# Filling the tensor engine's planned gaps in the front block of a two-layer perceiver kernel with dense bf16 products

**Profile.** One profiled execution on the slowest core, in us unless ns is written; L12 is line 12 of the kernel. 1 busy time (PEld: TensorE's weight loads), 2 busy tenths in 40 slices (PEclk: granted clock), 3 DMA queues, 4 the chain that ended last, 5 costly groups with the idle time before them and its releaser, 6 DMA issues. The chain is left out here.

```text
span 231.3 us, 3938 instructions; the slowest of 8 cores (228.0 to 231.3 us)
## 1 busy us (share of the span) xinstructions
PE 183.3 (79%) x1375; PEld 140.3 (61%) x1377; DVE 139.9 (60%) x424; ACT 119.5 (52%) x315; POOL 34.5 (15%) x75
## 2 busy tenths in 40 slices
PE   6755577574832299989699999886899999999993
PEld 6333234132322299888433455664679999999993
DVE  1479677868662715973547677778679536744312
ACT  2522866848521323323339867862467744866550
POOL 6113000000020099700110000306101001000000
PEclk9985755555555559999999999999589999999999
DMA  5999999910000000000000000000000000000000
GB/s 113 268 340 326 324 322 337 323 49 0 0 1 0 1 0 3 0 0 3 0 0 4 0 3 4 0 3 0 0 0 3 1 0 4 0 26 0 0 3 23
DMA packets 2921, 14.37 MB, mean 62 GB/s; under 512 B 324, under 2 KB 1622, under 8 KB 2134
## 3 DMA queue, kind: packets, MB, share of 16 engines
q1 hardware_dynamic: 2486, 13.87, 19.1%
q10 hardware_dynamic: 416, 0.26, 0.4%
HBM read 13.86 MB, written 0.26 MB: 61 GB/s over the span
## 5 line engine op out<-in xcount | busy, mean ns | idle before, releaser
L1573 ACT ACTIVATE d_h<-d_bk,c_w 128x256 f32<-128x256 f32 x64 | 25.0, 474 | 17.7 <-PE d_bk L1469 17.7
L1485 PE MATMUL d_bk<-c_w,d_h 128*128 128x128 f32 x256 | 31.1, 275 | 0.0
L1485 PEld LDWEIGHTS d_bk<-c_w,d_h 128*128 128x128 f32 x256 | 30.0, 192 | 0.1
L1467 PE MATMUL d_bk<-d_fT_hi,c_w_hi 128*128 128x256 f32 x64 | 19.5, 304 | 0.0
L1730 DVE SCALAR_TENSOR_TENSOR c_x<-d_bk,d_comb,c_x 128x128 f32<-128x128 f32 x32 | 9.8, 346 | 15.6 <-PE d_bk L1485 15.6
L1507 ACT ACTIVATE d_prob<-d_bk,d_negtop 128x128 f32<-128x128 f32 x64 | 17.8, 383 | 2.0 <-PE d_bk L1348 1.6
L1468 PE MATMUL d_bk<-d_fT_lo,c_w_hi 128*128 128x256 f32 x64 | 17.9, 279 | 0.0
L1469 PE MATMUL d_bk<-d_fT_hi,c_w_lo 128*128 128x256 f32 x64 | 17.9, 279 | 0.0
L1638 DVE TENSOR_REDUCE d_negtop<-d_bk 128x4 f32<-128x512 f32 x16 | 10.6, 686 | 7.9 <-PE d_bk L1338 7.9
L518 PE MATMUL b_y<-b_h,c_w 128*128 128x256 f32 x12 | 7.3, 714 | 8.6 <-DVE b_h L754 8.6
L662 POOL TENSOR_TENSOR c_rstd<-c_ve,c_neghalf 128x2 f32<-128x2 f32 x6 | 4.2, 697 | 58.8 <-DVE c_ve L679 58.8
(11 more groups left out here) (276 smaller groups left out, 430.5 us busy)
## 6 DMA issues: line engine op xcount, KB each, us to landing
c_w<-ffn_w SPq DMA_DIRECT2D x2, 2048.0 KB, 21.2
c_gate<-ffn_gate SPq DMA_DIRECT2D x1, 2048.0 KB, 29.7
c_up<-ffn_up SPq DMA_DIRECT2D x1, 2048.0 KB, 35.5
c_down<-ffn_down SPq DMA_DIRECT2D x1, 2048.0 KB, 40.3
c_w<-pack SPq DMA_DIRECT2D x1, 1224.0 KB, 12.1
c_w<-pack SPq DMA_DIRECT2D x1, 594.0 KB, 9.9
c_ctx_t<-ctxT SPq DMA_DIRECT2D x2, 256.0 KB, 6.1
c_ctx_n<-ctx SPq DMA_DIRECT2D x1, 512.0 KB, 8.1
```

Of the source, the lines that this page charges most:

```text
L1467: nc.tensor.matmul(bank, chip.w1_hi[:, e, inner], fT_hi[:, i % 2, :], start=True, stop=False)
L1485: last = nc.tensor.matmul(answer_bank(i, t), h[:, i % 2, m, t * P:(t + 1) * P], chip.w2[:, e * M + m, :], start=(m == 0), stop=(m == M - 1))
L1573: nc.scalar.activation(h[:, i % 2, m, :], pair(bank_h[m // 2])[:, m % 2, :], ACT.Gelu, bias=chip.weight("b1")[:, e * M + m:e * M + m + 1]) ...
```

**Starting point.**

- device time, 3 runs: median 235.92 us (233.75 to 253.69)
- profiled execution, its own time: 233.09 us
- its span (slowest core, core 2): 231.3 us
- spans of the 8 cores: 228.0 to 231.3 us
- mean granted clock of the 8 cores: 0.827 to 0.858
- busy share of the span: PE 79%, DVE 60%, ACT 52%, POOL 15%
- last task of the front block on PE: starts at 70.89 us

**Computes.**

```python
x = x + softmax((ln(x) @ Wq.T + bq) @ (ctx @ Wk.T + bk).T / 32) @ ctx
h = ln(x)
for l in range(3):
    xc = conv4(h) + cb[l]
    r  = sigmoid(xc @ wr[l].T + rb[l])
    i  = sigmoid(xc @ wi[l].T + ib[l])
    a  = sigmoid(log_a[l]) ** (8 * r)
    b  = sqrt(max(1 - a * a, 1e-6)) * (i * xc)
    h  = rmsnorm(scan(a, b) @ wo[l].T) * norm_w[l]
x = x + rmsnorm(h) * norm_out
router = softmax(ln(x) @ gate_w.T)          # first expert layer follows
```

**Change tried.** TensorE's stream gets products that nobody reads. Ahead of each of its own tasks, except `a_x` and `a_k`, it issues as many 128x512 bf16 products on a tile of ones, into a PSUM bank of their own, as fit into eight tenths of the gap that the plan foresees there, with 0.22 us taken for one (`DUMMY`, a constant already in the source). GpSimd sets the tile, with one more memset, and TensorE waits for it once. Evaluated for this plan, the counts add up to 117 products; those of the second recurrent layer are gate1 3 (half 0), gate0 6 (half 1), y 9 and 5, mean 2 and 2, together 27. Nothing else of the order or the arithmetic changes.

```diff
     WARM = 10
+    FILL = 0.8
-    ORDER, _, _ = front_plan()
+    ORDER, GAPS, _ = front_plan()
+    PE_TASKS = [name for name, (engine, _, _, _) in front_order().items() if engine == "PE"]
...
+        warm = sb("warm", [P, 512], BF16)
...
-        bank_w = bank("w")
+        bank_w, bank_f = bank("w"), bank("f")
...
+            def fill(task):
+
+                for _ in range(int(FILL * GAPS[task] / DUMMY)):
+                    nc.tensor.matmul(bank_f[:], warm[:, 0:P], warm[:], start=True, stop=True)
+
...
+            pe.wait_ge(warmed, 1)
             for task in ORDER:
                 what, l, u = task
                 w = slice(l * D, (l + 1) * D)
                 rows = lambda t: chip.xn[:, TPH * u + t, :]
+                if task in PE_TASKS and what not in ("a_x", "a_k"):
+                    fill(task)
...
+            nc.gpsimd.memset(warm[:], 1.0).then_inc(warmed, 1)
```

More of the change, by code:

```diff
@@ L410, in stage_front @@
         tiles_in = lambda tile, u: tile[:, cols[u]].rearrange("p (t d) -> p t d", d=P)
-        made, zeroed, owned, const = (sem(n) for n in ("made", "zeroed", "owned", "const"))
+        made, zeroed, owned, const, warmed = (sem(n) for n in ("made", "zeroed", "owned", "const", "warmed"))
         aggr_ready, mv_ready, rstd_ready, xn_ready = (
```

**Forecast.** The front block was taken as bound by a chain of waiting engines at half clock. Three layers (5.4 to 7.2 us) plus transposes (0.75), less some 0.5, gave about 7 us gain: 228.5 us, range 224.5 to 233.5.

**Effect.** Change in run time: -3.2%.

| | before | after |
|---|---|---|
| device time, median of 4 runs | 234.83 us (233.35 to 253.69) | 227.09 us (226.59 to 236.71) |
| ratio, 95% interval | | 0.968 (0.9604 to 0.9757) |
| profiled execution, its own time | 233.09 us | 226.68 us |
| its span (slowest core) | 231.3 us | 225.0 us |
| mean granted clock of the 8 cores | 0.827 to 0.858 | 0.953 to 0.969 |

The kernel is faster by 3.2%, about 7.5 us (0.032 of 234.83; by the interval 5.7 to 9.3). The ratio leaves out the executions in which a whole die ran slow, such as the two highest times in the table.

What follows compares the result with a forecast made beforehand.

Steps and rivals of the forecast that it cites:

- No engine is full, so the length of each product on the chain counts: Front block: TensorE, ScalarE and VectorE wait for one another; a 128x256 float32 product takes 0.62 us at upper clock, 1.22 lower.
- Three layers at 1.8 to 2.4 us each and 0.75 us for transposes, 6.2 to 8.0 us: Front block: each layer saves three to four times 0.60 us on gates, `y` and `mean`; three transposes add 0.25 each.
- the 0.25 us counted for those transposes: Front block: saving claimed for each of three transposes, 0.75 us together; a pair takes 0.44 us at upper clock, 0.69 lower.
- Half a us off for stretches in which the clock falls or dummies delay a task: Some 0.5 us deducted from the 6.2 to 8.0 us front-block gain, leaving about 7 us.
- The busy share would be brought to that of a window that kept its clock: Front block: 117 products at 0.22 us, 25.7 us, fill TensorE's idle time; upper clock level expected for most of it.
- The way to the other side: Recurrent layers: clock stays 0.50, 27 dummies take 11.9 us against 5.6 idle; three layers grow some 19 us, about 254.
- The size: Whole kernel: 228.5 us predicted, range 224.5 to 233.5, gain about 7 us; chance of faster by over 2% 0.76.
- All of it lies on the path to the end: Front block: the whole 6.2 to 8.0 us saving counts, as the next stage needs the router of both halves.

**Why the prediction was right.**

The main cause of the measured 3.2% is the granted clock. With the extra products in place it is 1.00 (2.4 GHz) from the start to the end of the front block, where it had been 0.50 (1.2 GHz) for most of it, and each of TensorE's own 128x256 float32 products takes 0.59 to 0.70 us where it took 1.06 to 1.22. With the same 117 products cut from 512 columns to 16 the clock was 0.50 again from 36 us to the end of the front block, but for 3 to 4 us on one core, and the ratio to the kernel before was 0.9987 (0.9943 to 1.0031): the instructions alone are worth nothing. The Trainium skill, in "TensorE: Matmul & The Clock Gate", Part 1, says that the gate grants half the rate or the full rate, by how busy the engine has lately been. The trace agrees as far as the two levels go: windows of one us here show 0.50 and 1.00, with other values only where the level changes.

- *No engine is full, so the length of each product on the chain counts.* Right. VectorE and ScalarE were busy as long as before (139.9 and 139.6 us, 119.5 and 119.6), and yet the front block became shorter by what the products on the chain lost: in a layer `y` and `mean` lost 0.52 us each (1.22 to 0.70) and the two gates 0.52 and 0.47 (1.19 to 0.67, 1.06 to 0.59), together 2.03 us, and from `y` to `y` the layer lost 2.08.
- *Three layers at 1.8 to 2.4 us each and 0.75 us for transposes, 6.2 to 8.0 us.* Right in sum: 6.63 us from the first task of the recurrent part to the last router task on the slowest cores, 6.49 by the medians of the eight. From `y` to `y` the layers gave 1.89 and 2.08 us. The two ends were uneven: 0.57 us ahead of the first `y`, 2.09 us from the third `y` to the last router task. Ahead of the first `y` only the gates gain: from the first transposes of half 0 to its first gate it was 3.42 us and is 3.41, so the 0.25 us counted for those transposes did not come. The clock of the kernel before had come back there anyway, between 25 and 29 us, but TensorE had next to nothing to run in that time.
- *Half a us off for stretches in which the clock falls or dummies delay a task.* Neither was there. The clock was 1.00 on all eight cores from 0 to 66 us. With 51 products instead of 117 the step from `y` to `y` was 12.30 us against 12.31 where the clock was up, so the other 66 delay nothing.
- *The busy share would be brought to that of a window that kept its clock.* The conclusion held, the reason was too simple: the share alone does not tell the level. In the kernel before, 4.16 of 6 us busy went with 0.50; with 51 products 3.71 of 6 went with 1.00. At 0.50 each product lasts longer, so the same share is less work, and what went before may count as well; no run here separates the two.
- *The way to the other side: the clock stays at 0.50 and the dummies (the extra products) overrun, 254 us.* Wrong as a scenario, by a step that the prediction did not take: extra products that overrun leave TensorE without idle time, and wherever filling began at 0.50 the clock came up in such a stretch. With the first 44 products left out, filling began at 0.50, a gate of the slowest core came 0.58 us late, and 2.4 to 5.4 us after the start of the product ahead of the first filled gap the clock was at 1.00 on every core; that kernel took 0.9796 (0.9703 to 0.9889) of the time before.
- *The size.* 228.5 us was forecast, a gain of about 7; measured were 227.09 us and about 7.5 us (5.7 to 9.3) by the ratio, and 6.3 us between the spans of the slowest cores. The lowest times, 233.35 and 226.59 us, are 6.8 us apart; the difference between these figures is scatter that no trace here explains. The closeness owes something to luck, since the 0.5 us taken off was not needed and the first transposes gave nothing.
- *All of it lies on the path to the end.* Right. On core 6, which no late dip of the clock disturbs in either trace, the last router task starts at 64.09 us instead of 69.90 and the span is 221.7 instead of 228.0 us: 5.8 us of the 6.3 are there by the end of the front block, although this core entered the recurrent part 0.5 us later. The stages behind took 0.5 us less; why was not followed up.

**What to carry to other kernels.**

Where TensorE's own products are short, wait on other engines, and run at half its clock, dense products into a spare bank can buy the clock back. Here they cost the chain nothing at the upper level, where they ended before the next task was ready, and delayed a gate by 0.58 us or more where they began at the lower one. What to count is the products on the chain, each at its two measured lengths. Check that the low clock is really where the chain runs: a stretch at the upper level in which the engine idles saves nothing. Less filling may hold the clock on some cores and not on others, so read all of them. A cut test with the same instructions and few columns tells the clock from everything else that such a change brings.

**What the runs showed of the hardware.**

- An extra product costs 0.216 us when several run in a row at the upper level, though a single one shows as 0.38: nine of them took 2.11 us ((2.11 - 0.38) / 8). The Trainium skill, in "TensorE: Matmul & The Clock Gate", Part 1, gives 215.7 ns from start to start for 512 columns at the full rate. The trace agrees.
- All eight cores filled their gaps with products on a tile of ones, and the granted clock was 1.00. The Trainium skill, in "TensorE: Matmul & The Clock Gate", Part 1, tells of a limiter that takes a die to 13/16 of the clock once three of its cores run dense products, and says that operands of all ones do not trip it. At 13/16 the step of 0.216 us would be 0.27 us, an estimate. The trace agrees with the exception: neither the step nor the granted clock shows the limiter. From 170 to 200 us of the changed kernel, with its own data, TensorE was busy for 30.00 of 30 us on every core, at 1.00 too.
- When the filling stopped, the clock outlived it by 3.8 to 8.4 us, with some products in between. When filling began at 0.50, the clock was back 2.4 to 5.4 us after the start of the product ahead of the first filled gap, with hardly any idle time since. Both spreads are those of the eight cores of one execution. Not every stretch without idle time brings the clock up: in the kernel before, core 2 worked from 48.50 to 51.81 us with hardly a pause and stayed at 0.50. With four tenths of each gap filled the clock was up most of the time, not all of it.
- Single cores lose the clock later, far from the change, and that has a share in which core is slowest. The windows of PE in the second attention and state space stretch, on cores 4 and 6 of the changed kernel:

```profile
156.00:162.00 6.00, 5.41 (x15) 0.53 0.00 0
```

```profile
156.00:162.00 6.00, 5.42 (x26) 1.00 0.00 0
```

Core 4 ends at 224.1 us, core 5 with the same dip at 225.0, and five cores without it at 221.4 to 221.9 us. Core 3 has no such dip and ends at 224.0 us, as it entered the recurrent part at 21.08 us and the others at 18.56 to 19.52. In the kernel before, cores 2, 3, 5 and 7 have a mean of 0.57 to 0.61 from 162 to 170 us and end at 231.1 to 231.3 us; cores 0, 4 and 6 have 1.00 there and end at 228.0 to 228.3. So the two slowest cores that the spans compare carried such a dip each, and cores with neither a dip nor a late entry gained about 6.5 us. Why a dip takes some cores and not others was not tried.
